# A perceiver block on one core: constants in one transfer, raw weights in dead context rows, low parts on VectorE, and 18 unread products on TensorE

## The edit

- All constants of attention and routing lie side by side in one DRAM array and come in one transfer from the sync engine, fourth in its list, after the rows of x (the identity matrix now beside the first of them) and the first context columns; before, fourteen transfers went out one by one from ScalarE's queue or the sync engine's.
- The ring of raw weights is gone. Piece n is written over context that has been used: columns of the first two tiles (pieces 0 to 7, once both tiles' scores are done) or their rows (8 to 10, once both outputs are done). No piece waits for another. The copy of the token weights, which writes to the same rows, waits for all subtractions instead.
- The subtraction runs on VectorE, not on GpSimd, and all eleven are listed between tile 0's token rows and expert 0.
- TensorE gets 18 products of a 128x128 tile of zeros (`warm`), in four groups before and between the first stages; each writes a bank that the next stage overwrites, and nothing reads them.
- The lists are reordered for this, with another set of `weigh` steps on GpSimd.

```diff
     "tensor": """
-        x0_t:0 x0_t:1 cross_scores:0 x0_t:2 x0_t:3 gelu_t:0 cross_out:0 centre:0 cross_scores:1 x1_t:0 bias:0
...
+        warm:10 x0_t:0 warm:3 cross_scores:0 centre:0 x0_t:1 warm:2 gelu_t:0 x0_t:2 x0_t:3 warm:3 cross_out:0
+        x1_t:0 bias:0 cross_scores:1 qkv:0 gelu_t:1 cross_out:1 x1_t:1 bias:1 qkv:1 scores:0 cross_scores:2
+        probs_t:0 scores:1 values:0 probs_t:1 project:0 values:1 gelu_t:2 cross_scores:3 tokens_t:0 cross_out:2
+        gelu_t:3 project:1 bias:2 route:0 x1_t:2 qkv:2 tokens_t:1 cross_out:3 expert:0 x1_t:3 expert:1 route:1
+        expert:2 qkv:3 expert:3 expert:4 scores:2 expert:5 weights_t:0 expert:6 weights_t:1 bias:3 expert:7
...
+        stats_0:0 mean_0:0 norm_0:0 stats_0:1 mean_0:1 stats_0:2 stats_0:3 mean_0:2 attn_constants:0 norm_0:1
+        mean_0:3 norm_0:2 norm_0:3 stats_1:0 mean_1:0 qkv:0 qk_sum:0 head_scale:0 heads_t:0 stats_1:1
...
-        token_rows:0 sums_inverse:1 value_scale:1 values_t:1 tokens_lo:0 attn_residual:1 stats_2:1 stats_1:2
-        mean_2:1 mean_1:2 top_two:0 top_difference:0 top_index:0 token_rows:1 qkv:2 qk_sum:2 tokens_lo:1
-        stats_1:3 mean_1:3 expert_up:0 top_two:1 expert:0 top_index:1 top_difference:1 expert_up:1 expert:1
...
+        sums_inverse:1 token_rows:0 value_scale:1 split:0 values_t:1 split:1 split:2 tokens_lo:0 split:3
+        stats_1:2 attn_residual:1 mean_1:2 stats_2:1 split:4 mean_2:1 token_rows:1 top_two:0 split:5 qkv:2
+        top_difference:0 top_index:0 split:6 qk_sum:2 tokens_lo:1 split:7 split:8 stats_1:3 split:9 mean_1:3
...
-        value_rows:0 cross_bias:1 eps_1:1 rsqrt_1:1 value_rows:1 split:0 scale_eps:0 eps_2:0 scale:0 rsqrt_2:0
-        split:1 resid_c:0 split:2 resid_a:0 split:3 eps_1:2 scale_eps:1 rsqrt_1:2 scale:1 split:4 top_second:0
...
-        x_first:0 x_rest:0 ctx_cols:0 ctx_rows:0 ctx_cols:1 ctx_rows:1 project_in:0 ffn_small:0 ctx_cols:2
-        ctx_cols:3 ctx_rows:2 ctx_rows:3 w12:0 w12:1 w12:2 w12:3 w12:4 w12:5 w12:6 w12:7 w12:8 w12:9 w12:10 w3:0
-        weights_copy:0 weights_copy:1 store:0 store:1""",
...
+        x_first:0 ctx_cols:0 x_rest:0 consts:0 ctx_rows:0 ctx_cols:1 ctx_rows:1 ctx_cols:2 ctx_cols:3 ctx_rows:2
+        ctx_rows:3 w12:0 w12:1 w12:2 w12:3 w12:4 w12:5 w12:6 w12:7 w12:8 w12:9 w12:10 w3:0 weights_copy:0
+        weights_copy:1 store:0 store:1""",
...
-WEIGHED_BY_VECTOR = frozenset({0, 2, 3, 4, 5, 6, 10, 12, 14, 15, 17, 18, 19, 20, 21, 22, 23, 24, 25, 26, 27, 28, 29, 30, 32, 33, 34, 36, 37, 38, 39, 40, 41, 42, 43})
-W_RING = 4
...
-        x_sb = sb("x_sb", [P, NT, D])
+        ident_x_sb = sb("ident_x_sb", [P, 1 + NT, D])
+        ident_sb, x_sb = ident_x_sb[:, 0, :], ident_x_sb[:, 1:1 + NT, :]
+        consts_sb = sb("consts_sb", [P, consts.shape[1]])
+        field, at = {}, 0
+        for name, width in fields.items():
+            field[name] = consts_sb[:, at:at + width]
+            at += width
+        wqkv_sb, bqkv_sb, centre_sb, wo_sb, bo_sb = (field[n] for n in ("wqkv", "bqkv", "centre", "wo", "bo"))
+        gate_sb, rms_col, qn_sb, kn_sb, ids_sb = (field[n] for n in ("gate_w", "rms", "qn", "kn", "expert_ids"))
+        hmask_sb, bmask_sb = field["head_mask"], field["batch_mask"]
+        bias_sb = field["score_bias"].rearrange("p (g t) -> p g t", g=NKV)
...
-        w12 = sb("w12", [P, W_RING, 2, SPLIT * P])
...
+        def w_raw(n):
+
+            rows = ctx_c[:, n, :] if n < 2 * BT else ctx_r[:, 4 * BT - 1 - n, :, :].rearrange("p c d -> p (c d)")
+            return rows.rearrange("p (k f) -> p k f", k=2)
+
+        assert PIECES <= 4 * BT and 2 * SPLIT * P == S
...
+        def wait_split(engine, n):
+            by = "vector" if ("split", n) in plan("vector") else "gpsimd"
+            pieces = [m for stage, m in plan(by) if stage == "split"]
+            engine.wait_ge(s["w_lo_by_" + by], pieces.index(n) + 1)
...
                 if stage == "x_first":
-                    sp.dma_start(x_sb[:, 0:1, :], x_t[:, 0:1, :]).then_inc(s["x_first_in"], 16)
+                    sp.dma_start(ident_x_sb[:, 0:2, :], ident_x[:, 0:2, :]).then_inc(s["x_first_in"], 16)
                 elif stage == "x_rest":
-                    sp.dma_start(x_sb[:, 1:NT, :], x_t[:, 1:NT, :]).then_inc(s["x_rest_in"], 16)
+                    sp.dma_start(ident_x_sb[:, 2:1 + NT, :], ident_x[:, 2:1 + NT, :]).then_inc(s["x_rest_in"], 16)
...
-                elif stage == "project_in":
-                    sp.dma_start(wo_sb[:], wo).then_inc(s["wo_in"], 16)
-                    sp.dma_start(bo_sb[:], bo.partition_broadcast(P)).then_inc(s["wo_in"], 16)
-                elif stage == "ffn_small":
-                    sp.dma_start(rms_col[:], rms_col_d).then_inc(s["ffn_small_in"], 16)
-                    sp.dma_start(gate_sb[:], gate_w).then_inc(s["ffn_small_in"], 16)
-                    sp.dma_start(ids_sb[:], expert_ids.partition_broadcast(P)).then_inc(s["ffn_small_in"], 16)
+                elif stage == "consts":
+                    sp.dma_start(consts_sb[:], consts).then_inc(s["consts_in"], 16)
                 elif stage == "w12":
-                    if n >= W_RING:
-                        sp.wait_ge(s["w_lo_done"], n - W_RING + 1)
-                    sp.dma_start(w12[:, n % W_RING, :, :],
-                                 w12_d[:, :, n * SPLIT * P:(n + 1) * SPLIT * P]).then_inc(w12_in[n % W_RING], 16)
+                    if n < 2 * BT:
+                        sp.wait_ge(s["h_done"], 2)
+                    else:
+                        sp.wait_ge(s["cross_done"], 2)
+                    sp.dma_start(w_raw(n), w12_d[:, :, n * SPLIT * P:(n + 1) * SPLIT * P]).then_inc(w12_in[n], 16)
                 elif stage == "w3":
                     sp.dma_start(w3_sb[:], w3).then_inc(s["w3_in"], 16)
                 elif stage == "weights_copy":
                     sp.wait_ge(s["wT_done"], TPH * (n + 1))
                     sp.dma_start(w_dram[n], wT[:, TPH * n:TPH * (n + 1), :].rearrange("e t p -> e (t p)")).then_inc(s["w_stored"], 16)
                     sp.wait_ge(s["w_stored"], 16 * (n + 1))
-                    sp.wait_ge(s["h_done"], 2)
+                    sp.wait_ge(s["w_lo_by_vector"], pieces_split("vector"))
+                    sp.wait_ge(s["w_lo_by_gpsimd"], pieces_split("gpsimd"))
...
+                if stage == "warm":
+
+                    pe.wait_ge(s["warm_set"], 1)
+                    o = bank_free(*order[at + 1])
+                    for _ in range(q):
+                        pe.matmul(o[:, 0:P], warm_sb[:], warm_sb[:], start=True, stop=True)
+                elif stage == "x0_t":
+                    pe.wait_ge(s["x_first_in"], 16)
...
-                    pe.wait_ge(s["wqkv_in"], 32)
-                    pe.matmul(bank_free(stage, q)[:, 0:QK + KV], centre_sb[:], wqkv_sb[:], start=True,
+                    pe.wait_ge(s["consts_in"], 16)
+                    pe.matmul(bank_free(stage, q)[:, 0:QK + KV], centre_sb, wqkv_sb, start=True,
...
-                        pe.wait_ge(s["w_lo_done"], c // SPLIT + 1)
+                        wait_split(pe, c // SPLIT)
...
-                if stage == "small_loads":
-                    act.dma_start(ident_sb[:], ident).then_inc(s["ident_in"], 16)
-                    act.dma_start(centre_sb[:], centre).then_inc(s["wqkv_in"], 16)
-                    act.dma_start(wqkv_sb[:], wqkv).then_inc(s["wqkv_in"], 16)
-                    act.dma_start(bqkv_sb[:], bqkv.partition_broadcast(P)).then_inc(s["attn_in"], 16)
-                    act.dma_start(hmask_sb[:], head_mask).then_inc(s["attn_in"], 16)
-                    act.dma_start(qn_sb[:], qn_col).then_inc(s["attn_in"], 16)
-                    act.dma_start(kn_sb[:], kn_col).then_inc(s["attn_in"], 16)
-                    act.dma_start(bmask_sb[:], batch_mask).then_inc(s["attn_in"], 16)
-                    act.dma_start(bias_sb[:], score_bias).then_inc(s["attn_in"], 16)
...
-                    act.wait_ge(w12_in[q % W_RING], 16 * (q // W_RING + 1))
-                    act.activation(w12_hi[:, :, cols], w12[:, q % W_RING, :, :], ACT.Copy).then_inc(s["w_hi_done"], 1)
+                    act.wait_ge(w12_in[q], 16)
+                    act.activation(w12_hi[:, :, cols], w_raw(q), ACT.Copy).then_inc(s["w_hi_done"], 1)
...
-                elif stage == "split":
-                    cols = slice(q * SPLIT * P, (q + 1) * SPLIT * P)
-                    pool.wait_ge(s["w_hi_done"], q + 1)
-                    pool.tensor_tensor(w12_lo[:, :, cols], w12[:, q % W_RING, :, :], w12_hi[:, :, cols].bitcast(F32),
-                                       ALU.subtract).then_inc(s["w_lo_done"], 1)
...
+            dve.memset(warm_sb[:], 0.0).then_inc(s["warm_set"], 1)
...
-                    dve.wait_ge(s["attn_in"], ATTN_IN)
-                    dve.tensor_scalar(kmask_sb[:], hmask_sb[:], qn_sb[:, 0:1], kn_sb[:, 0:1], ALU.mult,
+                    dve.wait_ge(s["consts_in"], 16)
...
+                elif stage == "split":
```

(73 more changed lines are left out.)

134 lines of the change are left out of this document (50 added, 84 removed).

## The computation

```python
def cross(x, w1, w2):                       # w1 = w2 = context
    h = jnp.einsum('eth,efh->etf', x, w1)
    return jnp.einsum('etf,efh->eth', jax.nn.gelu(h, approximate=True), w2)

def attn(x):                                # causal, alibi bias; top 64 of 32 keys: all of them
    q = rmsnorm(heads(x @ wq + bq), qn_w); k, v = heads(x @ wkv + bkv); k = rmsnorm(k, kn_w)
    att = softmax(mask(q @ k.T * scale + bias))
    return (att @ v) @ wo + bo

def ffn(x):
    y = rmsnorm(x) * rms_w
    vals, idx = jax.lax.top_k(y @ gate_w.T, 2)
    w_full = scatter(softmax(vals), idx)    # 8 weights for each token
    h = silu(y @ W1[e].T) * (y @ W2[e].T)   # for every expert e
    return x + sum(w_full[e] * (h @ W3[e].T) for e in experts)

x = x + cross(layernorm(x), ctx, ctx)
x = x + attn(layernorm(x))
x = x + ffn(layernorm(x))
```

## Baseline

| | |
|---|---|
| median of 3 runs | 125.11 us (124.66 to 126.93) |
| the profiled execution | 125.9 us, span 124.1 us |
| busy in the span | TensorE 92.9, VectorE 67.5, GpSimd 55.1, ScalarE 48.6 us |
| TensorE's granted clock | 0.931 of full in the mean |
| subtraction on GpSimd (L683, 128x512) | 11 of 1.289 us, 14.2 us |
| a product of 128x512 on VectorE (L753) | 0.67 us |
| load of w3, issue to landing | 6.7 us |

### Profiler output for the unedited kernel

How to read it: one execution, slowest core, us unless ns; L and a number is a source line. 1 busy time by engine, 2 the same in 40 slices (tenths; PEclk the granted TensorE clock), 3 DMA queues, 4 the chain that set the end, 5 groups by cost and what they waited for, 6 DMA issues and landing times. The chain is left out here.

```text
span 124.1 us, 2084 instructions
## 1 busy us (share of the span) xinstructions
PE 92.9 (75%) x670; PEld 72.5 (58%) x670; DVE 67.5 (54%) x193; ACT 48.6 (39%) x119; POOL 55.1 (44%) x106
## 2 busy tenths in 40 slices
PE   0158888755599759779682059999988999999981
PEld 0103625323466449648471035998878999999860
DVE  0620012686330476897970079977653666665941
ACT  4013257144955956427340035246433334233010
POOL 1720013410795469999970067589993000001200
PEclk9999999999855999999998555999999999999999
DMA  3999999995035312003193990000000892000101
GB/s 88 344 349 347 410 329 430 423 389 198 0 90 164 90 19 70 0 3 85 18 404 140 345 237 5 0 0 5 0 0 3 284 275 41 0 0 0 42 0 42
DMA packets 11145, 17.59 MB, mean 142 GB/s; under 512 B 1648, under 2 KB 9984, under 8 KB 9984
## 3 DMA queue, kind: packets, MB, share of 16 engines
q1 hardware_dynamic: 9840, 17.07, 40.7%
q10 hardware_dynamic: 1296, 0.41, 1.5%
HBM read 17.19 MB, written 0.28 MB: 141 GB/s over the span
## 5 line engine op out<-in xcount | busy, mean ns | idle before, releaser
L835 DVE TENSOR_TENSOR ffn_h<-ctx_c 128x256 f32<-128x256 f32 x24 | 12.9, 540 | 15.2 <-DMA ctx_c<-w_dram 7.8
L483 PE MATMUL ps_D<-ffn_h,w_sb 128*128 128x256 f32 x44 | 14.8, 421 | 6.9 <-DVE ffn_h L835 6.9
L692 POOL TENSOR_TENSOR ffn_h<-ctx_c 128x256 f32<-128x256 f32 x8 | 6.1, 765 | 27.8 <-PE ps_A L483 19.7
L683 POOL TENSOR_TENSOR w_lo<-w,w_hi 128x512 fp32r<-128x512 f32 x11 | 14.2, 1289 | 6.6 <-ACT w_hi L579 6.5
L483 PEld LDWEIGHTS ps_D<-ffn_h,w_sb 128*128 128x128 f32 x44 | 7.4, 209 | 7.1 <-DVE ffn_h L835 7.1
L472 PE MATMUL ps_C<-yT_hi,w_hi 128*128 128x256 f32 x28 | 10.1, 361 | 1.5 <-DVE ctx_c L823 1.4
L472 PE MATMUL ps_A<-yT_hi,w_hi 128*128 128x256 f32 x30 | 11.1, 371 | 0.0
L483 PE MATMUL ps_A<-ffn_h,w_sb 128*128 128x256 f32 x44 | 11.1, 379 | 0.0
L472 PE MATMUL ps_B<-yT_hi,w_hi 128*128 128x256 f32 x30 | 10.5, 351 | 0.0
L389 PE MATMUL ps_A<-ctx_c,x0T 128*32 128x512 f32 x32 | 6.0, 831 | 3.4 <-DVE pre L765 1.9
L473 PE MATMUL ps_B<-yT_lo,w_hi 128*128 128x256 f32 x30 | 8.4, 280 | 0.0
(11 more groups left out here) (126 smaller groups left out, 239.3 us busy)
## 6 DMA issues: line engine op xcount, KB each, us to landing
ctx_c<-in_ctx_cols SPq DMA_DIRECT2D x4, 1024.0 KB, 12.2
ctx_r<-in_ctx_rows SPq DMA_DIRECT2D x4, 1024.0 KB, 15.1
w<-in_w SPq DMA_DIRECT2D x11, 256.0 KB, 3.1
ctx_c<-w_dram SPq DMA_DIRECT2D x2, 1024.0 KB, 5.2
w_sb<-in_w SPq DMA_DIRECT2D x1, 1408.0 KB, 6.7
ctx_r<-w_dram SPq DMA_DIRECT2D x2, 576.0 KB, 7.3
ctx_r<-w_dram SPq DMA_DIRECT2D x4, 96.0 KB, 7.0
out<-resid SPq DMA_DIRECT2D x2, 128.0 KB, 1.8
```

Source lines behind the costliest of these rows:

```text
L483: pe.matmul(o[:, 0:HALF], w3_sb[:, c, :], ffn_h[:, i % H_RING, :], start=(c == 0), stop=(c == CHUNKS - 1)).then_inc(s["down_done"], 1)
L683: pool.tensor_tensor(w12_lo[:, :, cols], w12[:, q % W_RING, :, :], w12_hi[:, :, cols].bitcast(F32), ALU.subtract).then_inc(s["w_lo_done"], 1)
L692: pool.tensor_tensor(ffn_h[:, i % H_RING, :], ffn_v[:, i % V_RING, :], weights_of(c, h), ALU.mult).then_inc(s["weighed_by_gpsimd"], 1)
L835: dve.tensor_tensor(ffn_h[:, i % H_RING, :], ffn_v[:, i % V_RING, :], weights_of(c, h), ALU.mult).then_inc(s["weighed_by_vector"], 1)
```

## Measured

The kernel now needs 7.7% less time.

| | before | after |
|---|---|---|
| median | 125.65 us (10 runs) | 116.23 us (10 runs) |
| range | 124.66 to 126.93 | 114.42 to 117.38 |
| span of the profiled execution | 124.1 us | 114.4 us |
| busy: TensorE, VectorE, GpSimd, ScalarE | 92.9, 67.5, 55.1, 48.6 us | 94.9, 70.2, 43.6, 48.1 us |
| TensorE's granted clock, mean | 0.931 | 0.955 |

The ratio is 0.9227, with a 95% interval of 0.9175 to 0.9279: faster by 7.7%. The forecast was 114 us, range 109.5 to 119. Executions over 1.5% longer than the fastest of the same kernel are left out of the ratios and their intervals but not of the medians, so a ratio is not always the quotient of the medians beside it.

A forecast was written before the change was run, and what follows sets the result against it. TensorE works almost without a break from 90 us, so what leaves earlier stalls moves the end. 125.1 - 6.9 - 1.5 - 1.5 - 1.5 + 0.5 = 114.2 us; predicted 114 us, range 109.5 to 119.

The forecast's parts named there:

- The stall of 6.9 us goes entirely: TensorE's wait before the first product of `down`: earlier w3 and store of token weights remove all 6.86 us.
- 1.5 us from the half clock after the stall: TensorE's work at granted clock 0.50, from 70 to about 76 us: without the stall, 1.5 us come back.
- 1.5 us from constants that arrive before they are needed: Early, VectorE waits for constants until 18.00 us: one transfer ends this, up to 2.35 us, 1.5 taken.
- 1.5 us from a GpSimd freed of 14.2 us of subtractions: GpSimd, between the steps of routing and head scaling: losing 14.2 us of subtractions gains 1.5 us.
- 0.5 us paid for eleven subtractions on VectorE: VectorE, 30 to 45 us, about half idle: eleven subtractions near 0.67 us, 7.4 us together, charged 0.5.
- The products of zeros cost nothing and bring nothing: TensorE: the 18 products of zeros run in idle time, counted as zero.
- The rival of the prediction: Broadcast waits for the last subtraction, VectorE delays tokens and weights, the stall returns: 128 us; slower given 0.02.

## Review

### Why the prediction was right in its sum and wrong in several of its steps

The main cause of the measured 7.7% (125.65 to 116.23 us) is the place of one transfer. Before, the 1408 KB of w3 could only be issued at 60.79 us, because the sync engine stood at the ring of raw weights, and the 8 KB of token weights had to follow it; they were stored and ready for the broadcast at 67.11 us. TensorE, which needs them for `down`, stood still for 6.9 us. In the changed kernel w3 leaves at 28.42 us and the broadcast at 59.41. With only w3 held back again, TensorE stood 3.7 us ahead of `down`, and of the 9.4 us of gain 4.0 were left (122.09 us beside 126.07). With only the order of the sync engine's list changed in the kernel before, w3 going ahead of the last two pieces of raw weights and the token weights ahead of the last, the first product of `down` came at 65.20 us instead of 72.74, and the gain was 4.8 us (121.01 beside 125.80). So this one cause carries about half of the gain or a little more at the end.

The traces say that little of what was gained ahead of `down` was left there. TensorE reached its first product of `down` at 65.88 us before, and then stood until 72.74; in the changed kernel it reached it at 66.40, with six products more behind it (121 since its first expert product, against 115). Of the 9.7 us between the spans, 6.3 stand at that product and 3.4 lie behind it, where TensorE was busy 43.8 us instead of 46.8, with less half clock and less work left.

Point by point, the prediction's steps, in the order of its sum:

- *The stall of 6.9 us goes entirely, since the store starts as soon as the token weights are there and no longer waits behind w3.* Right in the mechanism and the size: TensorE has no idle time ahead of the first `down`. The way was narrower than forecast, though. The token weights came 2.0 us later (58.06 us against 56.04), not at the old time, and the store's fall from 5.7 to 1.3 us was needed to pay for that.
- *1.5 us from the half clock after the stall.* Too low for the stall's own half clock and too high for the whole: by the granted clock about 2.3 us were lost behind the stall, and 1.7 are lost behind the new idle time, so the clock gives back about 0.6 (estimates from the clock and the length of each stretch); TensorE's busy time in the same work fell by 1.2 us in all. Before, 72.74 to 76.24 us had a granted clock of 0.50; now 53.53 to 57.60 has 0.61. The Trainium skill, "TensorE: Matmul & The Clock Gate", Part 1, says that the array runs at 1.2 GHz when it has been idle and at 2.4 GHz when kept busy; the trace agrees in both kernels, with the fall each time in or behind an idle stretch.
- *1.5 us from constants that arrive before they are needed.* Expert work begins 2.1 us sooner, with constants, lists and zeros together. What was wrong is the single cause. With the constants in one transfer as the only change, the kernel took 126.18 us (ratio 1.006): the rest of x came behind the first context columns, and the old list has the transposes of tile 1 ahead of the scores of tile 0. With the constants late again in the changed kernel, the first expert product came 3.7 us later, the first product of `down` 2.7 us later, and the time was 118.04 us. Transfer and lists are one step.
- *1.5 us from a GpSimd freed of 14.2 us of subtractions.* This step failed as it was argued. GpSimd's last step towards the token weights ended at 55.22 us, against 55.40 before: without the subtractions the end of that chain moved by 0.2. The token weights were complete 2.0 us later all the same, since TensorE, which transposes them, came to it only at 57.34 us. It had stood 3.7 us (49.84 to 53.53 us) for the keys of tile 2, and then ran at a clock of 0.61. These keys, which pass through GpSimd too, were ready 1.0 us later than before (53.48 against 52.47), while TensorE was there 3.2 us sooner (49.84 against 53.01), by its earlier start and by its new list. The prediction took what lies on an engine for what lies on its chain. GpSimd's small steps also slow down beside VectorE's subtractions, all between 33.5 and 47.4 us (shown at the end); how much of the 1.0 us is that and how much the new order of GpSimd's list is not shown.
- *0.5 us paid for eleven subtractions on VectorE.* The price of one on VectorE was right: 0.68 us. What the step left out is what would happen with them on GpSimd once raw weights lie in dead rows. With them put back there and all else changed, the kernel took 122.47 us beside 125.80, so that of the 9.4 us of gain 3.3 were left: the move is worth about 6 us in this kernel, not minus 0.5. In that run the last subtraction ended at 64.20 us instead of 47.4 and the broadcast left 4.9 us late. TensorE did not wait for it. It had already lost its time to a late step of GpSimd (2.50 us of waiting near 60 us) and to the half clock behind that, and came to `down` at 71.64 us.
- *The products of zeros cost nothing and bring nothing.* Wrong in both halves, and nearly right in the sum. They bring full pace sooner: eight score products take 1.07 us with them and 1.94 without. They cost places in an in-order list. Without them the kernel was not slower (115.40 us beside 125.80), and its first expert product came 0.6 us sooner.

The sum said 11.4 us less the 0.5, so 10.9; the medians say 9.4. By the two profiled executions, 9.7 us apart, 2.1 came from the earlier start, 6.9 from the stall, 2.9 from small waits ahead of it, 0.3 from later ones and 1.2 from less busy time, and 3.7 went to the new wait. So the 1.5 us forecast for GpSimd can't be found as such, and 2.9 us of small waits, which the prediction did not name, paid for most of the new one. That the sum came so near is in part luck: the large term was right, and the errors of the small ones nearly cancel. The rival of the prediction was a broadcast held up by the last subtraction, with the stall back ahead of `down`. With the subtractions on VectorE the last one ended 10.7 us ahead of the token weights; with them on GpSimd the broadcast was held, but no stall stood ahead of `down`.

What stays open: how much of the 2.1 us earlier start reaches the end, as the intervals of the kernel with late constants (0.9223 to 0.9382) and of the changed kernel overlap; what the new wait of 3.7 us costs at the end, since no kernel without it was run (in four variants of the changed kernel it was 3.7, 2.1, 2.3 and 2.2 us); and how the 6 us of the subtractions divide between the rows' early reuse and GpSimd's time.

### What to carry to other kernels

Read an in-order DMA list like an engine: ask what the issuer waits for, and what large transfer stands ahead of a small one that a chain needs; 8 KB behind 1408 KB took 5.3 to 5.7 us instead of 1.3 to 2.0. When buffers are reused to free such a list, find the last reader of the reused rows and the next writer: here the last read ended at 47.4 us on one engine and at 64.2 on another, and the next write had to wait for it. Time taken off an engine is worth nothing until the chain through that engine has been followed in its new list, and a step that one engine finishes in time still waits for its turn in the next engine's list.

### What the runs showed of the hardware that was not expected

GpSimd's small operations take 2.1 to 3.6 times as long while VectorE subtracts. GpSimd's timeline in the changed kernel, with VectorE's subtractions running from 43.13 to 47.36 us with short gaps:

```profile
43.05 1.00 POOL L655 TENSOR_SCALAR resid<-x,resid_a,resid_c 128x128 f32<-128x128 f32 x1
...
44.37 0.64 POOL L659 CAST top_idf<-top_id 128x2 f32<-128x2 uint32 x1
44.98 0.64 POOL L662 TENSOR_SCALAR pick<-pick 128x1 f32<-128x1 f32 x1
45.58 0.19 POOL L665 TENSOR_SCALAR pick<-pick 128x1 f32<-128x1 f32 x1
45.78 0.87 POOL L670 TENSOR_SCALAR w_first<-consts_sb,top_idf,pick 128x8 f32<-128x8 f32 x1
```

and three of VectorE's subtractions in that time:

```profile
44.21 0.75 DVE L807 TENSOR_TENSOR w_lo<-ctx_c,w_hi 128x512 fp32r<-128x512 f32 x1
44.88 0.68 DVE L807 TENSOR_TENSOR w_lo<-ctx_r,w_hi 128x512 fp32r<-128x512 f32 x1
...
45.69 0.67 DVE L807 TENSOR_TENSOR w_lo<-ctx_r,w_hi 128x512 fp32r<-128x512 f32 x1
```

An operation that starts while a subtraction runs ends just after it: the cast at 45.01 behind 44.96, the next step at 45.62 behind 45.56, the step at 45.78 at 46.65 behind 46.36. The one at 45.58, which starts as one subtraction ends and ahead of the next, takes 0.19 us. So GpSimd seems to stand until the subtraction is over, and not to run at a lower pace. The same operations in the kernel with the subtractions on GpSimd:

```profile
43.01 0.45 POOL L655 TENSOR_SCALAR resid<-x,resid_a,resid_c 128x128 f32<-128x128 f32 x1
...
44.99 0.18 POOL L659 CAST top_idf<-top_id 128x2 f32<-128x2 uint32 x1
45.15 0.19 POOL L662 TENSOR_SCALAR pick<-pick 128x1 f32<-128x1 f32 x1
...
45.50 0.41 POOL L670 TENSOR_SCALAR w_first<-consts_sb,top_idf,pick 128x8 f32<-128x8 f32 x1
```

Four of them take 3.15 us against 1.23 (1.00 + 0.64 + 0.64 + 0.87, and 0.45 + 0.18 + 0.19 + 0.41). Moving the subtractions off GpSimd thus costs time in what stays there. The Trainium skill, "GPSIMD Engine Reference", 1. Specifications, says that GpSimd shares its SBUF interfaces with VectorE and contends with VectorE instructions that have two SBUF inputs; the subtraction has two, and these rows agree. Spans on GpSimd are rough, so the ratio is surer than the single numbers. It also happens the other way round: with the subtractions on GpSimd, VectorE's step `xn` (128x128) took 1.28 us beside one of them in the kernel before, against 0.35 in the changed kernel.

TensorE's first products ran at nearly half pace although the granted clock in the slices of the first 15 us reads 9: the eight score products of tile 0 took 1.93 us in the kernel before, and those of tile 1, from 16.11 us on, 1.06. For the start of a kernel the duration of equal products is the better witness.
